# Graph steps, attention and two layer norms on one core: the order of roots and gathers on GpSimd in the tail

## The edit

In the tail of GpSimd the root of tile 0 of the first norm moves ahead of the first gather of z. After it gathers and roots alternate: gather 0, root 1, gather 1, root 2, gather 2, root 3. What follows stays as it was.

```diff
             def tail(cc):
-                gather_z(cc - 1, range(PAIRS))
                 root(0, cc, 0, 1)
+                gather_z(cc - 1, range(1))
+                root(0, cc, 1, 1)
+                gather_z(cc - 1, range(1, PAIRS))
+                root(0, cc, 2, 1)
                 gather_z(cc - 1, range(PAIRS, PAIRS + 1))
-                root(0, cc, 1, 1)
-                root(0, cc, 2, 1)
                 root(0, cc, 3, 1)
                 pool.wait_ge(ln_dve[0], cc + 1)
                 gather_z(cc - 1, range(PAIRS + 1, NT))
```

## The computation

```python
# x: (16, 512, 128), adj: (512, 512), 256 edges src -> dst
def gnn(x):                       # 8 Euler steps, linear in h
    h = x @ fc_in_w.T + fc_in_b
    for _ in range(8):
        ax = einsum('nm,bmd->bnd', adj, h)
        h = h + (alph * 0.5 * (ax - h) + h @ w_eff - h + x0) / 8
    return h
def attend(H):                    # per edge, softmax over the edges of a source
    Xq, Xv = H @ W_lin.T, H @ W_val.T
    e = leaky_relu(Xq[:, src] + Xq[:, dst], 0.2) . a + log(adj[src, dst] + 1e-8)
    attn = softmax of e over the edges with the same src
    return segment_sum(attn * Xv[:, dst], src) @ W_out.T
x = layernorm(x + gnn(x))
out = layernorm(x + attend(x))
```

## The kernel as it stood

| what | value |
|---|---|
| median of 3 runs | 402.57 us |
| profiled execution, its own time | 402.46 us |
| its span | 400.6 us |
| PE busy | 380.4 us (95%) |
| DVE busy | 252.9 us (63%) |
| ACT busy | 146.1 us (36%) |
| POOL busy | 115.8 us (29%) |
| chain that ended last, whole span | PE 83%, DVE 7%, issue 3%, POOL 3%, ACT 2%, DMA 1% |
| granted clock, mean | 0.995 |
| gathers of z (`r<-u_rows_d,small`) | 12, 5.2 us median from issue to landing |

### Profiler output for the unedited kernel

How to read it: one execution, slowest core, us unless ns; L and a number is a source line. 1 busy time by engine, 2 the same in 40 slices (tenths; PEclk the granted TensorE clock), 3 DMA queues, 4 the chain that set the end, 5 groups by cost and what they waited for, 6 DMA issues and landing times.

```text
span 400.6 us, 5421 instructions
## 1 busy us (share of the span) xinstructions
PE 380.4 (95%) x1954; PEld 328.6 (82%) x1954; DVE 252.9 (63%) x733; ACT 146.1 (36%) x317; POOL 115.8 (29%) x139
## 2 busy tenths in 40 slices
PE   4999999999999999999999999999999999988990
PEld 3778898899888988998889989888899898865670
DVE  6888847355595353866566439656664486667876
ACT  3321322241206233214062762231536722245453
POOL 3601040030014500051666400417573001083114
PEclk9999999999999999999999999999999999999997
DMA  7200000300002400600544105215431130141015
GB/s 218 51 2 0 0 2 0 108 0 2 0 0 80 132 2 0 185 26 26 102 114 128 52 26 153 85 54 79 132 106 52 54 105 2 52 79 27 4 52 158
DMA packets 26943, 24.54 MB, mean 61 GB/s; under 512 B 2978, under 2 KB 20260, under 8 KB 26916
## 3 DMA queue, kind: packets, MB, share of 16 engines
q1 hardware_dynamic: 23348, 17.90, 14.3%
q0 software_dynamic: 2752, 6.29, 7.6%
q10 hardware_dynamic: 816, 0.00, 0.1%
HBM read 15.28 MB, written 8.91 MB: 60 GB/s over the span
## 4 chain that ended last, share of the span: by engine, by line
PE 83%; DVE 7%; issue 3%; POOL 3%; ACT 2%; DMA 1%; SPq 0%; DVEq 0%; POOLq 0%
PE yps L723 25%; PE left L791 22%; PE left L813 16%; PE att L723 6%; PE yps L756 6%; PE att L779 2%; PE att L820 1%; POOL rstd L496 1%; POOL r L439 1%; PE yps L735 1%; DMA r<-in_adj_dram 1%; DVE tv L1276 1%; DVE st L1292 1%; DVE xraw L1329 1%; DVE y2l L1343 0%
## 5 line engine op out<-in xcount | busy, mean ns | idle before, releaser
L723 PE MATMUL yps<-rh,kth 128*128 128x384 f32 x192 | 65.1, 339 | 0.0
L723 PE MATMUL yps<-rh,ktl 128*128 128x384 f32 x192 | 64.3, 335 | 0.0
L723 PE MATMUL yps<-rl,kth 128*128 128x384 f32 x192 | 64.2, 334 | 0.0
L1234 DVE TENSOR_TENSOR ktl<-left,kth 128x512 fp32r<-128x512 f32 x32 | 22.0, 688 | 39.0 <-ACT kth L545 38.9
L1242 DVE TENSOR_TENSOR y2l<-yps,y2h 128x256 fp32r<-128x256 f32 x32 | 13.6, 424 | 49.3 <-ACT y L569 49.1
L568 ACT ACTIVATE y2h<-yps 128x256 fp32r<-128x256 f32 x32 | 12.3, 385 | 75.5 <-PE yps L723 75.5
L401 POOL CAST xh<-xraw 128x512 fp32r<-128x512 f32 x15 | 9.7, 643 | 94.8 <-DVE attn L1371 55.0
L723 PEld LDWEIGHTS yps<-rh,kth 128*128 128x128 f32 x192 | 36.1, 188 | 0.5 <-issue 0.2
L723 PEld LDWEIGHTS yps<-rl,kth 128*128 128x128 f32 x192 | 36.1, 188 | 0.3
L723 PEld LDWEIGHTS yps<-rh,ktl 128*128 128x128 f32 x192 | 36.0, 188 | 0.0
L553 ACT ACTIVATE y<-y,shift,rstd 128x128 f32<-128x128 f32 x48 | 19.5, 483 | 35.8 <-POOL shift L417 26.8
(11 more groups left out here) (301 smaller groups left out, 908.1 us busy)
## 6 DMA issues: line engine op xcount, KB each, us to landing
xraw<-in_x_dram SPq DMA_DIRECT2D x16, 256.0 KB, 4.1
x_rows<-y SPq DMA_DIRECT2D x12, 256.0 KB, 2.0
r<-x_rows SPq DMA_DIRECT2D x3, 1024.0 KB, 5.7
out_dram<-r SPq DMA_DIRECT2D x12, 256.0 KB, 2.3
u_rows_d<-tv SPq DMA_DIRECT2D x6, 256.0 KB, 2.1
r<-in_adj_dram SPq DMA_DIRECT2D x4, 256.0 KB, 4.1
out_dram<-xraw SPq DMA_DIRECT2D x4, 256.0 KB, 2.6
r<-u_rows_d,small POOLq DMA_INDIRECT x12, 5.2
```

The costliest lines, as they stand in the source:

```text
L723: mm = pe.matmul(out_ap, l, r, start=(i == 0), stop=(i == len(todo) - 1))
L1234: dve.tensor_tensor(ktl[:, b % 2, j, :], left[(j - 1) % 2][:, :], kth[:, b % 2, j, :].bitcast(F32), ALU.subtract).then_inc(left_free, 1)
```

## Forecast, written ahead of the run

The prediction took the tail to be bound by latency, its chain of waits running through GpSimd, with no work removed. From 402.57 us it subtracted 1.1 us, giving 401.5 us, between 400.9 and 402.5.

## Measured

The kernel needs nearly the same time, 0.4% less.

The kernel takes 401.27 us (median of 20 runs, 400.78 to 403.43) against 402.65 us before (20 runs, 402.23 to 404.94): 1.38 us less, ratio 0.996 with a 95% interval of 0.9947 to 0.9973. The times of every kernel here spread over 2 to 3 us. In four of the eight profiled executions TensorE's products stand at about half pace for a few microseconds, which costs 1 to 2 us; the profiled execution after the change (402.56 us, span 400.8 us) is one of these, so its span says nothing of the gain and its tail has to be read up to the place where the clock falls.

The account below looks back on a forecast made before the run.

Parts of the forecast that it names:

- two gathers delayed the first root: GpSimd's tail: tile 0's moments are done at 351.79 us, its root ends at 355.31; root first, the shift comes 1.9 us earlier.
- the alternation: GpSimd's tail: gathers between roots give part back; tile 2's shift near 359.8 instead of 361.00, 1.1 to 1.2 us gained.
- having the root first: Start of the forecast's sum: with tile 0's root ahead of all gathers on GpSimd, it should end at about 353.4 us.
- The mis-sized term: First root on GpSimd: from 351.8 us, a wake-up of 0.1 and about 1.5 for addition and power, ending about 353.4.
- One turn of gather and root: GpSimd's tail after the first root: each turn takes 3.16 us, so roots end near 353.4, 356.6, 359.7 and 362.9.
- the later gathers hold up nothing: Gathers of tiles 0 to 2 issue up to 4.5 us later; statistics of z, at 361 us and after, do not wait.
- The way to slower: Gathers on GpSimd each begin 1.1 us late instead of 0.19; kernel takes about 403.3 us; chance of slower 0.08.

## Review

### Why the prediction was right

Main cause: the second root of the first norm can start only when VectorE has its moments and GpSimd is free, and before the change both came late. Two gathers of about 1.6 us each stood ahead of the first root, so that VectorE waited 2.34 us for it and took the moments of the second tile only at 356.51 us; then a third gather held GpSimd up to 357.10. Now the moments are taken at 354.34 us and one gather stands ahead of the second root. That root ends at 356.36 us instead of 358.46, and VectorE's shift of the third tile (tile 2, as they are numbered from 0) stands 9.92 us instead of 11.33 behind its first addition of the tail. In an execution whose tail ran at full clock, 1.38 us of this arrive at the first statistics of the attention output (38.22 us behind that addition instead of 39.60). The kernel went from 402.65 to 401.27 us.

- That two gathers delayed the first root by about 2 us: right in size. It ended at 353.14 instead of 355.31, and the shift behind it moved by 2.17 us (forecast 1.9). Almost all of it was the work of the second of the two: with only the first put back ahead of the root, it ended at 353.45.
- That the alternation gives part of this back, so that only about 1.1 us of it survive: right in mechanism. With the first root alone moved ahead, and all three gathers behind it, the second root ended 10.43 us behind VectorE's first addition of the tail instead of 8.79, and the kernel took 405.2 us. With the second gather alone moved behind the first root, the first root was 1.8 us earlier, and nothing was gained (402.58 us): VectorE then waited 1.80 us for the second root. With the third gather alone moved behind the third root, the first root stayed late and the trace gained 0.1 us. So it takes both, an early first root and no more than one gather between the first root and the second. The bare number of gathers ahead of a root is not enough: with the first root alone moved there were three ahead of the second root, as before the change, and it ended 1.64 us later, as the first gather no longer ran while GpSimd would be idle anyway.
- That having the root first matters: the forecast began its sum there, and this was more than the case asks. With the first gather put back ahead of the first root, the shift of tile 2 came at 359.58 instead of 359.57, and the time was 401.64 beside 401.34 us of the change, measured side by side. In an earlier measurement the swapped order took 402.34 us, with half of its ten executions above 402.7; the traces agree within 0.01 us, but a small difference in time is not ruled out. GpSimd is idle up to the moments of tile 0, so one gather ahead of the root costs only 0.3 us, and the second root, which then follows without a gather, takes it back.
- The mis-sized term: the first root was put at 1.5 us after a wake-up of 0.1 us. The wake-up took 0.08 us, and the root 1.29 us (351.85 to 353.14). The estimate came from a root that ran behind a gather, where the two times it names are 1.36 us apart (357.10 to 358.46), which it rounded up to 1.5. One turn of gather and root was put at 3.16 us and took 3.22, 3.17 and 3.16 us. So the roots ended at 353.1, 356.4, 359.5 and 362.7 us where 353.4, 356.6, 359.7 and 362.9 stood in the forecast, and the gain was 1.4 us, not 1.1 to 1.2.
- That the later gathers hold up nothing: right. The statistics of z of tile 0 started at 360.56 us with no wait, 7.25 us after their gather began at 353.31, and those of tile 1 at 365.15 us with none, 8.59 us after theirs.
- The way to slower that it named, each gather beginning 1.1 us after what it follows, did not come: it was 0.17 to 0.19 us behind a root. The gather that waits for VectorE began 0.80 us after the centring ended (363.86 to 364.66).

Each gather here keeps GpSimd busy for about 1.6 us and lands some 5 us after its issue (median of the four in the tail), a landing for which GpSimd does not wait. The Trainium skill, "DMA: Bandwidth & Descriptors", section "SWDGE vs HWDGE vs iDMA", says that for GpSimd's transfers a core of that engine runs code that computes the descriptors; the trace fits it, as GpSimd is busy for 1.61 to 2.06 us with each gather of the changed tail, but what it does in that time no run here shows.

What stays open: how often an execution meets the lower clock, and whether that hangs on the order of this tail. Four executions with such a stretch were profiled; that the other late ones had one too is not shown.

### What to carry to other kernels

When one engine both issues transfers and takes a link of the critical chain, count for each link how many transfers stand ahead of it in program order; moving one item helps only if no later link inherits its delay (with the first root alone moved, the kernel here went from 402.67 to 405.20 us), so judge the whole order and not its parts. A transfer costs next to nothing where the engine would wait for its operand anyway (0.3 us for the first root here); otherwise it belongs behind a link, as long as its data are read late enough. When the gain is under half a per cent, compare a stretch of the trace counted from a common event as well as the medians: two medians here (402.34 us of 10 runs and 401.27 of 20) differed by 1.1 us for orders whose stretches agreed within 0.01 us.

### What the runs showed of the hardware

GpSimd's small additions took longer beside VectorE's splits. The addition of epsilon on 128x4 took 0.20 us with VectorE idle (351.85 us after the change), but 0.55 us when VectorE was in a split (`y2l<-y,y2h`, the part of y that its rounded copy leaves over), which reads two operands from SBUF. Timelines of GpSimd and VectorE in the kernel before:

```profile
359.07 0.55 POOL L494 TENSOR_TENSOR moment<-moment,eps 128x4 f32<-128x4 f32 x1 [0.61 <-DVE moment L1312]
...
361.68 0.56 POOL L494 TENSOR_TENSOR moment<-moment,eps 128x4 f32<-128x4 f32 x1 [0.97 <-DVE moment L1312]
```

```profile
358.91 0.66 DVE L1343 TENSOR_TENSOR y2l<-y,y2h 128x512 fp32r<-128x512 f32 x1
...
361.52 0.66 DVE L1343 TENSOR_TENSOR y2l<-y,y2h 128x512 fp32r<-128x512 f32 x1
```

Both additions end 0.05 to 0.06 us after the split does (359.62 after 359.57, 362.24 after 362.18). With the first root and first gather swapped back, an addition at 355.11 ran beside VectorE's addition from PSUM (355.09 to 355.78) and took 0.20 us. This was read from the traces and not tested by a run of its own. The Trainium skill, "GPSIMD Engine Reference", section "Specifications", says that GpSimd shares its SBUF interfaces with VectorE and contends with instructions of two SBUF inputs; the traces agree, with 0.55 against 0.20 us.

The other finding is where four executions lost time. After the change it was at the last products (385.75 to about 389 us): 512-column products 0.43 us apart, the 1.2 GHz of the two clocks, instead of 0.23; the windows of that execution show a granted clock of 0.50 of full speed from 386 to 388 us, where the kernel before had 1.00. TensorE had been busy 4.36 of the 5 us from 380 to 385. That does not set the execution apart: with the first root and first gather swapped back it was busy 4.36 of the same 5 us as well, and the clock stayed at 1.00. With the first root alone moved, TensorE was idle for 3.46 us, up to 361.68 us; its granted clock was 1.00 up to 360 us, 0.58 from 360 to 362 and 0.50 from 362 to 366. With 1.83 us idle at the same place, the kernel before stayed at 1.00.

In the second profiled execution of the changed kernel (402.87 us) it was at the start instead: the first products of the program, from 10.98 to 14.5 us, stood 0.43 us apart, and VectorE's first addition of the tail came at 351.43 instead of 349.65 us. The same happened with the third gather alone moved behind the third root (addition at 351.45). The granted clock in the windows is 1.00 there all the same, so at the start the lower clock is read from the distance of the products alone. TensorE's timeline of the second execution:

```profile
10.98 0.77 PE L792 MATMUL left<-p1h,xh 128*128 128x512 f32 x1 [0.43 <-DVE p1l L1114]
11.55 0.63 PE L792 MATMUL left<-p1l,xh 128*128 128x512 f32 x1
11.97 0.63 PE L792 MATMUL left<-p1h,xl 128*128 128x512 f32 x1
...
14.80 0.39 PE L792 MATMUL left<-p1h,xh 128*128 128x512 f32 x1
15.03 0.39 PE L792 MATMUL left<-p1l,xh 128*128 128x512 f32 x1
```

In the first execution of the same kernel these products started at 10.69, 11.00 and 11.23 us.

The Trainium skill, "TensorE: Matmul & The Clock Gate", section "Part 1: The HAM clock gate (the "warmup" mystery)", says that the number of products at the lower clock differs from run to run of one kernel. The traces agree, as far as the distance of the products shows it: in one execution of the changed kernel the first products stood 0.43 us apart, in the other 0.23 from the second on.
